# New work lists for TensorE, VectorE, ScalarE and GpSimd in a fused attention and mixture-of-experts kernel on eight cores

### Which function is being tuned?

```python
# attention, on 8x8 patches of the normed image, 8 groups
q = einsum('bgihw,goi->bgohw', xg, wq)
offsets = tanh(einsum('bchw,oc->bohw', gelu(conv(q, off_w1) + off_b1), off_w2)) * 4   # 2x2 keys a patch
kv = grid_sample_bilinear(xg, vgrid_scaled); k, v = kv @ wk, kv @ wv
bias = sign(pos) * log1p(abs(pos))                  # pos: query grid - sampled key positions
bias = relu(relu(bias @ cpb_w1 + cpb_b1) @ cpb_w2 + cpb_b2) @ cpb_w3 + cpb_b3
x = x + out_w @ (softmax(q k * scale + bias) v) + out_b
# mixture, per image: 256 tokens, 8 experts x 128 slots
logits = xn @ se.T                                  # 256 x 1024
slots = softmax(logits, over tokens).T @ xn
h = gelu(slots @ w1); processed = h @ w2            # 256 -> 1024 -> 256
t = t + softmax(logits, over slots) @ processed
```

### What does the change do?

Each engine's list has the same pieces as before in another order. Among other things one more `up` of image 0 stands ahead of its first `gather`; the logits, their transposes and the dispatch weights of image 1 stand elsewhere between the `up`s of image 0; in image 1's second half the `gather`s stand at other places among the `up`s. The ring's turns follow TensorE's list. Three dummy products are added after the first `queries`, two after the second, the two between `offsets` and `sampling_offsets` become seven, and the one ahead of the chunks goes. On ScalarE the copies of q come earlier and wait for the products of VectorE's convolution; the logarithm of the positions stands ahead of the activation that was there to load its table. In the diff, the ring's turns and parts of the lists of GpSimd, VectorE and ScalarE are cut.

```diff
--- before.py
+++ after.py
@@ -115,18 +115,19 @@
 
 RING_USES = (
     _of(0, "tokens", 0) + _of(1, "tokens", 0) + _of(0, "offsets", 0) + _of(0, "samples", 0) + _of(0, "last", 0)
-    + _of(0, "kv", 0) + _of(0, "lastT", 0) + _of(0, "sim", 0) + _of(0, "seT", 0, 1) + _of(0, "last", 1)
-    + _of(0, "lastT", 1) + _of(0, "pv", 0) + _of(0, "seT", 2, 3) + _of(0, "proj", 0) + _of(0, "last", 2)
-    + _of(0, "xnT", 0) + _of(0, "lastT", 2) + _of(0, "logit", 0, 1) + _of(0, "last", 3) + _of(0, "logit", 2)
-    + _of(0, "logitT", 0, 1) + _of(0, "lastT", 3) + _of(0, "logit", 3) + _of(0, "logitT", 2, 3)
-    + _of(0, "disp", 0, 1) + _of(0, "up", 0, 1, 2) + _of(1, "pv", 0) + _of(0, "up", 3) + _of(0, "comb", 0)
-    + _of(0, "disp", 2) + _of(0, "up", 4) + _of(0, "disp", 3) + _of(1, "proj", 0) + _of(0, "up", 5)
...
@@ -402,27 +403,53 @@
                 bias_last_weights()
                 spread_positions(0)
                 spread_positions(1)
-                pool.wait_ge(g.w_samp_ready, 1)
                 spread_positions(2)
-                spread_positions(3)
                 slot_embeds_norm(0)
                 slot_embeds_scale(0)
+                spread_positions(3)
                 slot_embeds_norm(1)
+                biased(0)
+                pool.wait_ge(g.w_samp_ready, 1)
                 slot_embeds_scale(1)
+                w1_low(0)
                 pool.wait_ge(g.attn_ready, 4)
-                biased(0)
-                w1_low(0)
                 prep_rn(0)
                 pool.wait_ge(g.p_xn_ready, TILES)
                 w1_low(1)
-                for i in range(4):
-                    hidden_low(0, i)
                 biased(1)
+                hidden_low(0, 0)
+                hidden_low(0, 1)
+                hidden_low(0, 2)
+                hidden_low(0, 3)
...
@@ -785,92 +812,101 @@
                 slot_embeds_low(3)
                 bias_h2(13)
                 prep_normT(0)
+                bias_h2(14)
                 bias_sum(2)
-                bias_h2(14)
                 bias_h2(15)
                 logit(0, 0)
+                col_maxima(0, 0)
                 bias_sum(3)
+                col_maxima(0, 1)
                 softmax(1)
-                col_maxima(0, 0)
-                col_maxima(0, 1)
                 logit(0, 1)
                 row_maxima(0, 0)
                 col_maxima(0, 2)
+                z_low(0, 0)
                 col_maxima(0, 3)
-                z_low(0, 0)
+                z_low(0, 1)
                 row_maxima(0, 1)
-                z_low(0, 1)
-                col_reciprocals(0, 0)
                 disp_low(0, 0)
                 disp_low(0, 1)
                 z_low(0, 2)
...
+                comb_low(0, 2)
                 hidden_high(0, 7)
-                comb_low(0, 2)
                 hidden_high(0, 8)
+                prep_normT(1)
                 hidden_high(0, 9)
+                w2_low()
                 comb_low(0, 3)
-                prep_normT(1)
                 hidden_high(0, 10)
+                logit(1, 0)
+                row_maxima(1, 0)
                 hidden_high(0, 11)
-                w2_low()
-                logit(1, 0)
                 logit(1, 1)
-                hidden_high(0, 12)
-                hidden_high(0, 13)
                 col_maxima(1, 0)
                 col_maxima(1, 1)
-                row_maxima(1, 0)
                 row_maxima(1, 1)
                 z_low(1, 0)
+                col_maxima(1, 2)
+                hidden_high(0, 12)
+                col_maxima(1, 3)
                 z_low(1, 1)
-                col_maxima(1, 2)
-                col_maxima(1, 3)
+                hidden_high(0, 13)
+                row_reciprocals(0)
+                z_low(1, 2)
                 hidden_high(0, 14)
+                disp_low(1, 0)
+                col_reciprocals(1, 0)
+                disp_low(1, 1)
+                z_low(1, 3)
                 hidden_high(0, 15)
-                z_low(1, 2)
-                z_low(1, 3)
-                col_reciprocals(1, 0)
-                col_reciprocals(1, 1)
-                disp_low(1, 0)
-                disp_low(1, 1)
                 disp_low(1, 2)
+                g_low(0, 0)
+                hidden_high(1, 0)
...
@@ -899,6 +935,7 @@
 
                 def queries(m):
                     act.wait_ge(g.q_ps_ready, m + 1)
+                    act.wait_ge(g.prod_ready, KEYS * (m + 1))
                     copy(q[:, m * TOK:(m + 1) * TOK], ps_q[m][:, 0:TOK]).then_inc(g.q_ready, 1)
 
                 def tokens(m):
@@ -1086,36 +1123,37 @@
                 load_table(ACT.Gelu, 0)
                 normed(0)
                 normed(1)
+                queries(0)
                 bias_weights()
+                offset_gelu()
+                queries(1)
+                offset_tanh_by_group()
+                position_log()
+                load_table(ACT.Ln, 1)
+                load_table(ACT.Tanh, 2)
                 tokens(0)
-                offset_gelu()
-                queries(0)
-                offset_tanh_by_group()
-                load_table(ACT.Ln, 1)
-                position_log()
-                queries(1)
-                load_table(ACT.Tanh, 2)
                 act.wait_ge(g.for_bias, 16)
                 offset_tanh()
                 bias_h1(0)
                 bias_h1(1)
                 act.wait_ge(g.for_samples, 16)
...
                 slot_embeds_high(3)
+                bias_h2(11)
                 bias_h1(13)
-                bias_h2(11)
                 bias_h1(14)
                 bias_h2(12)
                 bias_rows_out(2)
+                bias_h1(15)
                 prep_normT(0)
-                bias_h1(15)
                 logit(0, 0)
                 bias_rows_out(3)
                 logit(0, 1)
-                softmax_exp(1)
                 disp_exp(0, 0)
                 disp_exp(0, 1)
                 z_high(0, 0)
                 disp_exp(0, 2)
                 z_high(0, 1)
-                disp_exp(0, 3)
                 disp_high(0, 0)
                 disp_high(0, 1)
...
@@ -1511,28 +1565,32 @@
                 normed_channels(0)
                 normed_channels(1)
                 queries(0)
+                keep_clock(3)
                 queries(1)
+                keep_clock(2)
                 tokens(0)
                 tokens(1)
                 keep_clock(3)
                 offsets()
-                keep_clock(2)
+                keep_clock(7)
                 sampling_offsets()
                 keep_clock(3)
                 layer1(0)
                 layer1(1)
-                keep_clock(1)
-                for n in range(5):
-                    chunk(n)
+                chunk(0)
+                chunk(1)
+                chunk(2)
+                chunk(3)
+                chunk(4)
                 samples()
                 chunk(5)
                 layer3(0)
                 keys_values()
                 chunk(6)
-                bias_by_token(0)
                 chunk(7)
                 scores()
                 slot_embedsT(0)
+                bias_by_token(0)
                 slot_embedsT(1)
                 layer3(1)
                 chunk(8)
@@ -1549,16 +1607,16 @@
                 layer3(2)
                 chunk(13)
                 prep_channels(0)
+                chunk(14)
                 bias_by_token(2)
-                chunk(14)
                 chunk(15)
                 logit(0, 0)
+                layer3(3)
                 logit(0, 1)
-                layer3(3)
                 logit(0, 2)
                 logitT(0, 0)
+                bias_by_token(3)
                 logitT(0, 1)
-                bias_by_token(3)
                 logit(0, 3)
                 hidden_in(0, 0)
                 logitT(0, 2)
@@ -1577,57 +1635,76 @@
                 combine(0, 0)
                 dispatch(0, 2)
                 up(0, 4)
+                up(0, 5)
+                gather(0, 0, *every_piece)
                 dispatch(0, 3)
-                gather(0, 0, *every_piece)
                 projection(1)
-                up(0, 5)
+                up(0, 6)
                 combine(0, 1)
+                combine(0, 2)
                 gather(0, 1, *every_piece)
-                up(0, 6)
                 up(0, 7)
-                combine(0, 2)
-                gather(0, 2, *every_piece)
                 up(0, 8)
+                prep_channels(1)
                 up(0, 9)
                 combine(0, 3)
+                gather(0, 2, *every_piece)
                 gather(0, 3, *every_piece)
-                prep_channels(1)
                 up(0, 10)
+                logit(1, 0)
                 up(0, 11)
-                logit(1, 0)
                 logit(1, 1)
-                gather(0, 4, *every_piece)
+                up(0, 12)
+                up(0, 13)
                 logit(1, 2)
                 logit(1, 3)
-                up(0, 12)
-                up(0, 13)
                 logitT(1, 0)
+                gather(0, 4, *every_piece)
```

(232 more changed lines are left out.)

2 lines of the change are left out of this document (removed).

### What does the profiler show before the change?

The page is one execution under the profiler, slowest core; times in us unless marked ns, Lnnn a source line. Parts: engine busy times, 40 slices in busy tenths (PEclk is TensorE's granted clock), DMA queues, the critical chain, the costliest instruction groups (busy, mean ns, idle before and its releaser), DMA issues.

```text
span 198.2 us, 2988 instructions; the slowest of 8 cores (196.0 to 198.2 us)
## 1 busy us (share of the span) xinstructions
PE 187.5 (95%) x1101; PEld 151.6 (76%) x1101; DVE 99.6 (50%) x204; ACT 95.0 (48%) x188; POOL 70.2 (35%) x72
## 2 busy tenths in 40 slices
PE   6787999999999999999999998999999999999994
PEld 5555565554667777899889878899899998889994
DVE  2457563678618968494326279078530333121260
ACT  2088794768235896223335164977501233212230
POOL 2231369845400007466324050050630553334500
PEclk9997999999999999999999999999999999999999
DMA  5896000000150000000000000000000000000001
GB/s 121 204 289 232 26 5 2 0 0 0 30 185 0 0 3 0 2 0 3 0 0 2 0 5 0 0 0 3 0 26 30 0 0 0 3 0 0 0 3 53
DMA packets 4350, 6.08 MB, mean 31 GB/s; under 512 B 496, under 2 KB 3696, under 8 KB 4336
## 3 DMA queue, kind: packets, MB, share of 16 engines
q1 hardware_dynamic: 4336, 5.89, 10.3%
HBM read 5.37 MB, written 0.52 MB: 30 GB/s over the span
## 4 chain that ended last, share of the span: by engine, by line
PE 84%; DVE 6%; DMA 4%; issue 2%; ACT 2%; SPq 0%; DVEq 0%; ACTq 0%
PE bank L1223 60%; PE bank L1344 7%; DMA small_operands<-small 4%; PE bank L1355 2%; PE bank L1451 2%; PE bank L1442 2%; PE bank L1432 1%; PE bank L1333 1%; PE bank L1275 1%; PE bank L1389 1%; DVE col_max L671 1%; PE bank L1504 1%; PE bank L1286 1%; ACT dispT L1014 1%; DVE h L472 1%
## 5 line engine op out<-in xcount | busy, mean ns | idle before, releaser
L339 POOL TENSOR_TENSOR hidden_lo<-h_f,hidden_hi 128x512 fp32r<-128x512 f32 x32 | 41.5, 1298 | 87.0 <-DVE hidden_hi L726 87.0
L1053 ACT ACTIVATE h_f<-bank,col_rec 128x512 f32<-128x512 f32 x32 | 21.8, 689 | 53.0 <-PE bank L1223 51.4
L726 DVE CAST hidden_hi<-h_f 128x512 fp32r<-128x512 f32 x32 | 21.8, 683 | 49.1 <-ACT h_f L1053 49.1
L1223 PE MATMUL bank<-comb_hi,hidden_hi 128*128 128x256 f32 x128 | 36.9, 288 | 0.7 <-issue 0.7
L1223 PE MATMUL bank<-comb_lo,hidden_hi 128*128 128x256 f32 x128 | 36.2, 283 | 0.0
L1223 PE MATMUL bank<-comb_hi,hidden_lo 128*128 128x256 f32 x128 | 36.2, 282 | 0.0
L1223 PE MATMUL bank<-z_hi,disp_hi 128*128 128x512 f32 x64 | 25.8, 403 | 0.4 <-issue 0.4
L1223 PEld LDWEIGHTS bank<-comb_hi,hidden_hi 128*128 128x128 f32 x128 | 24.4, 191 | 1.1 <-POOL hidden_lo L339 0.9
L1223 PE MATMUL bank<-z_lo,disp_hi 128*128 128x512 f32 x64 | 25.2, 393 | 0.0
L1223 PE MATMUL bank<-z_hi,disp_lo 128*128 128x512 f32 x64 | 25.2, 393 | 0.0
L1223 PEld LDWEIGHTS bank<-comb_hi,hidden_lo 128*128 128x128 f32 x128 | 24.5, 191 | 0.2
(11 more groups left out here) (166 smaller groups left out, 346.7 us busy)
## 6 DMA issues: line engine op xcount, KB each, us to landing
w_in<-w SPq DMA_DIRECT2D x2, 1024.0 KB, 11.3
logits<-slot_embeds SPq DMA_DIRECT2D x1, 1024.0 KB, 15.2
small_operands<-small SPq DMA_DIRECT2D x1, 539.5 KB, 8.8
small_operands<-small SPq DMA_DIRECT2D x1, 521.5 KB, 8.8
xs<-x SPq DMA_DIRECT2D x2, 256.0 KB, 3.9
out<-xs SPq DMA_DIRECT2D x4, 128.0 KB, 1.7
small_operands<-small SPq DMA_DIRECT2D x1, 385.0 KB, 15.7
small_operands<-small SPq DMA_DIRECT2D x1, 212.5 KB, 7.1
```

The source lines that it names most:

```text
L339: pool.tensor_tensor(lo, h_f[:, i % 2], hi.bitcast(F32), ALU.subtract).then_inc(g.h_lo_ready, 1)
L726: dve.tensor_copy(h_p[s % 2][0][:, fh * BANK:(fh + 1) * BANK], h_f[:, i % 2]).then_inc(g.h_hi_ready, 1)
L1053: act.activation(h_f[:, i % 2], ring_bank("up", p, i)[:], ACT.Gelu, scale=col_rec[:, p, i // 2:i // 2 + 1])\
L1223: last = pe.matmul(ps, stationary[u], moving[v], start=first and i == 0 and j == 0, stop=final and i == len(steps) - 1 and j == len(TERMS) ...
```

### What were the times without the change?

| what | us |
|---|---|
| median of 3 runs (lowest to highest) | 199.23 (199.07 to 199.47) |
| the profiled execution, its own time | 200.0 |
| its slowest core's span (core 0) | 198.2 |
| spans of the other seven cores | 196.0 to 197.2 |
| TensorE busy in core 0 | 187.5 (95%) |
| VectorE, ScalarE, GpSimd busy | 99.6 (50%), 95.0 (48%), 70.2 (35%) |
| TensorE's share of the chain of waits | 84% |
| mean granted clock, core 0 and core 5 | 0.991, 0.999 |

### Did it help?

The kernel now needs 1.5% less time.

The kernel after takes 196.54 us (median of 4 runs, 196.11 to 196.67), the kernel before beside it 199.25 us (199.07 to 199.47). The medians differ by 2.7 us. The ratio is 0.985, 95% interval 0.982 to 0.987, which is 2.5 to 3.5 us less. I had forecast 198.0 us, in a range that began at 196.8.

What follows compares the result with a forecast made beforehand. From about 20 us on TensorE was taken to bound the kernel (busy 95%, 84% of the chain of waits). Sum: 199.2 - 1.8 (waits filled) + 0.4 (dummies) + 0.2 (new waits) = 198.0 us, range 196.8 to 199.3.

Steps and rivals of the forecast that it cites:

- four waits: TensorE idle ahead of image 0's third logit transpose, first gather, image 1's last two logit transposes: 0.37, 0.69, 0.72, 0.29 us.
- the term for these waits: Image 0's and image 1's logits and first gather: 1.8 us expected back of 2.1 us idle time.
- The clock: Sampling offsets, 1.97 us in core 0 against 1.13 in core 5: dummies should prevent the dip; nothing counted.
- The dummies' delay: Around the queries: five added dummies delay the offsets by at most about 1.0 us; 0.4 us taken.
- New waits: No place named: small new waits lose another 0.2 us.
- The forecast's other side: Around 105 to 130 us: late hidden tiles make gathers wait 2 to 3 us; 200.3 us with late offsets; slower 0.11.

Runs made afterwards that it cites:

- the middle lists alone: Kernel before with all four engines' new lists only from image 0's logits to image 1's dispatch weights: 196.44 us, ratio 0.987.
- the new head alone: Kernel before with dummies three and two around queries, seven ahead of sampling offsets, none ahead of chunks, and ScalarE's new first list: 198.68 us, ratio 0.9965.

### Why was the prediction wrong?

**The place was right, the size was not.** The prediction said that TensorE bounds the kernel, that the change can only fill its idle time, and named four waits: ahead of the third transpose of image 0's logits, of the first gather, and of image 1's last two logit transposes. They are filled, and they are the main cause of the result. With only the lists from image 0's logits to image 1's dispatch weights changed, and nothing else, the kernel took 196.44 us, against 196.54 for the kernel after and 199.2 for the kernel before. The forecast of 198.0 us, with a range from 196.8, was too high because the term for these waits was too small: 1.8 us, where 2.9 came out.

**The step that failed: it summed the idle column.** The prediction priced each wait by the idle time that the timeline prints ahead of a product. The four waits show 0.37, 0.69, 0.72 and 0.29 us of idle time, 2.1 in all, and the prediction took 1.8 of it. Moving one `up` ahead of the first gather, and nothing else, made every core 0.9 us shorter for a wait with 0.67 to 0.69 in that column. Image 0's logits done alone gave 0.7 us for 0.37. The two waits at image 1's logits are read from the timeline of TensorE in core 5 of the kernel before:

```profile
117.06 0.40 PE L1223 MATMUL bank<-w_hi,xnT_lo 128*128 128x512 f32 x1
117.30 0.39 PE L1223 MATMUL bank<-w_lo,xnT_hi 128*128 128x512 f32 x1
118.42 0.63 PE L1432 MATMUL bank<-small_operands,logits 128*128 128x128 f32 x4 [0.73 <-ACT dispT L1014]
119.33 0.63 PE L1432 MATMUL bank<-small_operands,logits 128*128 128x128 f32 x4 [0.28 <-ACT dispT L1014]
```

A product is shown as 0.39 us long, but the next one starts 0.24 us behind it when nothing holds it back. The idle time begins where the shown product ends, so 0.15 us of every wait is booked as busy, and the first group behind a wait is drawn out as well (four transposes in 0.63 us, 0.60 where they follow at once). From 117.30 to 118.42 it is 1.12 us where 0.23 to 0.24 is usual, a loss of 0.89; from 118.42 to 119.33 it is 0.91, where the chain of waits of the kernel after has 0.44 for such a group, a loss of 0.47. Together 1.36 us, not 1.01. All four waits, start to start, are worth 0.7 + 0.9 + 1.36 = 3.0 us; the middle lists alone took 2.9 us out of every core. So of the 1.1 us by which the term was too small, 0.3 is what the prediction took off the idle column, and some 0.8 is what the column leaves out. The Trainium skill, Perfetto Trace Analysis, Summary: the profiler window per engine type, has TensorE's reported time run from the start of the prefetch to an estimated end. The trace agrees, as the products shown above overlap. Behind the head of core 5, with 1,042 products before and after, TensorE's busy time fell from 170.8 to 169.6 us and its idle time from 3.6 to 2.1, so part of the gain came out of time that is booked as busy.

**The clock: it was counted as nothing, and it was something.** The prediction saw core 0 at half clock around the sampling offsets and took this for an oddity of the profiled run, since that run was 0.8 us above the median. That inference rested on one execution. In 31 of 33 executions of the kernel before at least one core fell, and in 30 the slowest core was one of them, about 0.8 us longer than a core that kept the full clock; the profiled run, 0.8 us above the median, was a slow one of the same kind. With the new head alone no core of 80 fell, and the kernel took 198.68 us against 199.21 (ratio 0.9965, 0.995 to 0.998). What TensorE did before the clock fell is in the rows: two dummies, 1.4 us of nothing ahead of the sampling offsets, and in some cores the sampling offsets and what followed them ran at half speed (1.97 us instead of 1.13 for the offsets of core 0). With seven dummies there, and five more around the queries, the idle time is 0.27 us and the granted clock stays at its upper level, 2.4 GHz; no run tells which of the dummies are needed. In the same run of the new head alone, 0.3 us of its gain was not the clock: VectorE's cast of the hidden tile ahead of image 1's column maxima took 0.69 us instead of 0.98, and the wait ahead of the logit transposes fell from 0.73 to 0.44 us. So of the 0.5 us the clock gave some 0.4 and the cast 0.3, less 0.2 for the later first product; the 0.4 is an estimate from these three. In both kernels the cast ends 0.27 to 0.28 us behind the GpSimd operation that runs beside it (core 5: 115.81 and 115.54, 114.89 and 114.61); why that operation came 0.3 us earlier against TensorE's products stays open. In the full change that wait is gone anyway.

**The dummies' delay was half of what was forecast.** 0.4 us was taken for the later sampling offsets and key positions; the first layer-2 product of the bias came 0.2 us later. Three dummies between the queries made the second image's query product 0.9 us later, at a point where VectorE was still busy with the first image's convolution, so the second convolution began only 0.2 us later (3.95 us behind the first transposes against 3.75, core 5).

**New waits.** 0.2 us was taken for them, and it is 0.27 net: 0.20 in the attention part, 0.07 behind the first `up` of image 1. In the attention part one wait grew by 0.7 us from start to start (1.73 against 1.04, ahead of the transposes of the attention weights), while others went, the largest of them with 0.31 us of idle time. The forecast's other side, hidden tiles served late while image 1's logits are drained, did not come in the full change, but its mechanism is real. With only image 1's stretch in the new order, ScalarE's split of w2 (1.91 us) stood ahead of its copy of the first logits, an `up` waited 0.5 us for the bank, and the cores gained 0.4 us; with the split moved ahead of the GELU of image 0's seventh `up` they gained 1.1.

**Why the waits at image 1's logits existed.** The transposes wait for ScalarE's exponentials, and these wait for the negated column maxima (`col_neg`), a VectorE operation on two columns. VectorE, then GpSimd, core 5 of the kernel before:

```profile
115.74 0.68 DVE L671 TENSOR_REDUCE col_max<-bank 128x2 f32<-128x512 f32 x1
116.45 0.77 DVE L674 TENSOR_SCALAR col_neg<-col_max 128x2 f32<-128x2 f32 x1
```

```profile
115.90 1.29 POOL L339 TENSOR_TENSOR hidden_lo<-h_f,hidden_hi 128x512 fp32r<-128x512 f32 x1 [0.36 <-DVE hidden_hi L726]
```

The first col_neg takes 0.77 us here, and the next one, with GpSimd idle, 0.17. The slow one ends at 117.22, where GpSimd's hidden_lo ends (117.19). The same operation in the kernel after, where the hidden tiles of image 0 come behind the maxima and GpSimd is idle until 117.23, core 5:

```profile
109.70 0.68 DVE L698 TENSOR_REDUCE col_max<-bank 128x2 f32<-128x512 f32 x1
110.42 0.17 DVE L701 TENSOR_SCALAR col_neg<-col_max 128x2 f32<-128x2 f32 x1
```

The last col_neg of image 1 in the kernel after takes 0.77 us again, from 117.78 to 118.55, and beside it stands a hidden_lo of GpSimd from 117.23 to 118.53; TensorE does not wait there. So the new order removes two things ahead of the transposes: hidden tiles in front of the first maxima, and GpSimd's work beside these. And it puts a gather between the first and the second transpose, so that what is left of the chain runs beside TensorE. I made no run that tells the three apart.

**The sum as it came out:** 2.9 us from the middle, 0.2 given back in the attention part, and for the head about 0.25 us net (0.5 us for the head alone, less the 0.3 that the middle removes too): some 3 us, an estimate added up from separate runs. Measured are 2.7 us between the medians and 2.5 to 3.5 by the ratio. The 0.05 us that head and attention part add in this sum can't be told from nothing: the kernel with the middle alone was as fast as the whole change.

### What carries over to other kernels?

Where TensorE bounds a kernel, price a wait from the start of the last product to the start of the next, less the usual distance of the two; the idle column and the busy share left out 0.15 to 0.35 us of every wait here, and with four waits in the sum that was some 0.8 us of the 1.5 between the forecast and the measured time. When one profiled core of eight shows a lower clock, ask for the clock of all cores in several executions before calling it chance, since the slowest core sets the time: here 30 of 33 slowest cores had such a dip. And when a stretch of one engine's list is reordered, look for the long piece in front of the copy that frees a bank: a 1.91 us split in the wrong place took more than half of the gain of a stretch.

### What did the runs show of the hardware?

Some VectorE operations took longer beside a GpSimd operation and ended with it. Besides col_neg (0.77 us against 0.17, in the kernel before and in the kernel after), the attention part of the kernel after shows it, ahead of the wait that grew from 0.25 to 0.93 us. VectorE of the kernel after, core 5, and of the kernel before, core 5:

```profile
39.13 0.80 DVE L618 TENSOR_TENSOR shifted<-sim,smax 128x64 f32<-128x64 f32 x1
```

```profile
39.66 0.23 DVE L591 TENSOR_TENSOR shifted<-sim,smax 128x64 f32<-128x64 f32 x1
```

GpSimd of the kernel after and of the kernel before, same cores:

```profile
38.58 2.50 POOL L391 TENSOR_TENSOR w_lo<-w_in,w_hi 128x512 fp32r<-128x512 f32 x2
```

```profile
34.44 3.62 POOL L375 TENSOR_SCALAR logits<-logits,se_sc 128x256 f32<-128x256 f32 x4
41.49 1.28 POOL L383 TENSOR_TENSOR xs<-xs,small_operands 128x512 f32<-128x512 f32 x1 [3.43 <-DVE attn L609]
```

In the kernel before GpSimd was idle from 38.06 to 41.49 us and the subtraction took 0.23 us; in the kernel after it fell into the first of two 1.25 us subtractions of GpSimd and took 0.80, until 39.93, 0.1 us behind that one's end at 39.83. The Trainium skill, SBUF — State Buffer, section Who interferes with whom, states such a rule: the two engines share a pair of ports, a VectorE instruction with two SBUF inputs blocks against a GpSimd instruction that reads SBUF, and so does one in a mode that uses both ports; a reduce does not. The trace agrees in these places, with the reduces ahead of col_neg at 0.68 us both beside hidden_lo and with GpSimd idle. No run here moved GpSimd's piece alone, so for the 0.57 us of the subtraction the cause is read from the two traces and not tested.

Half clock ahead of the bias products came in single cores and not in a whole die. In one execution of the kernel with only the middle changed, cores 2 and 5 had a mean of 0.990 and 0.991 and the other six 0.998 or more, with the same program and the same idle time ahead of the sampling offsets (1.42 or 1.43 us in each of the eight).
